# One-hots built over the limits of units, other unit limits for the listed nodes, and a conditional scatter group, in a four-layer graph network with residual and layer norm

**Profiler page.** One profiled execution on the slowest core, in us unless ns is written; L12 is line 12 of the kernel. 1 busy time (PEld: TensorE's weight loads), 2 busy tenths in 40 slices (PEclk: granted clock), 3 DMA queues, 4 the chain that ended last, 5 costly groups with the idle time before them and its releaser, 6 DMA issues.

```text
span 1024.2 us, 13421 instructions
## 1 busy us (share of the span) xinstructions
PE 462.8 (45%) x2853; PEld 343.8 (34%) x2876; DVE 698.9 (68%) x2449; ACT 497.8 (49%) x1322; POOL 719.3 (70%) x660
## 2 busy tenths in 40 slices
PE   3343663776765899988726300550046661000000
PEld 2342553554443566654415200440035451000000
DVE  6995888788766787667477586659479963798000
ACT  6552765666563667566532155624474640366200
POOL 6674777677771777777767387748777774777775
PEclk9565665656665899999966555675557766555555
DMA  6799569499999476755567389957999982653110
GB/s 181 235 289 271 148 151 295 118 330 318 318 311 339 167 242 230 235 200 190 197 199 248 121 205 298 344 184 191 300 301 349 316 275 56 198 165 134 52 51 32
DMA packets 224614, 224.90 MB, mean 220 GB/s; under 512 B 19218, under 2 KB 206475, under 8 KB 224495
## 3 DMA queue, kind: packets, MB, share of 16 engines
q1 hardware_dynamic: 193551, 153.22, 48.3%
q0 software_dynamic: 26624, 44.81, 16.3%
q10 hardware_dynamic: 4320, 25.56, 6.2%
HBM read 117.11 MB, written 132.74 MB: 244 GB/s over the span
## 4 chain that ended last, share of the span: by engine, by line
DVE 24%; POOL 20%; DMA 16%; issue 12%; PE 11%; ACT 6%; SPq 6%; DVEq 2%; ACTq 1%; POOLq 0%
POOL G L674 6%; POOL out_rows L713 5%; SPq L491 4%; POOL part_rows L687 4%; POOL x_and_z_of_nodes L657 4%; DVE area L1040 3%; DMA G<-part_rows,s0r 3%; DMA x_and_z_of_nodes<-area,sum_rows 3%; DMA area<-src_low_rows 3%; ACT area L814 2%; DMA G<-part_rows,previ 2%; DMA area<-x_and_z_of_nodes 2%; PE hp L2071 2%; DVE AC L1605 2%; POOL EC L706 2%
## 5 line engine op out<-in xcount | busy, mean ns | idle before, releaser
L645 POOL DMA_INDIRECT G<-x_in,srci x196 | 214.1, 1092 | 90.4 <-issue 55.4
L657 POOL DMA_INDIRECT x_and_z_of_nodes<-area,sum_rows x144 | 145.6, 1011 | 70.7 <-ACT area L814 39.0
L842 ACT ACTIVATE area<-area,AC 128x128 f32<-128x128 f32 x299 | 117.5, 479 | 44.4 <-DVE AC L1627 44.4
L782 ACT ACTIVATE UT<-segp,UT 128x1 f32 x168 | 44.0, 262 | 126.9 <-PE segp L1830 93.1
L674 POOL DMA_INDIRECT G<-part_rows,s0r x70 | 82.5, 1178 | 24.6 <-issue 17.7
L814 ACT ACTIVATE area<-hp,zero,inv 128x512 f32<-128x512 f32 x72 | 53.3, 778 | 63.2 <-DMA x_and_z_of_nodes<-area,sum_rows 48.0
L706 POOL DMA_INDIRECT EC<-x_and_z_of_nodes,idx x60 | 63.7, 1062 | 28.1 <-issue 16.5
L2065 PE MATMUL segp<-ZERO 128*128 128x390 f16 (+1 forms) x34 | 15.1, 444 | 148.5 <-DVE EC L1647 148.5
L1830 PE MATMUL segp<-SX,G 128*128 128x128 f32 x336 | 79.3, 425 | 3.3 <-ACT SX L768 3.3
L1830 PEld LDWEIGHTS segp<-SX,G 128*128 128x128 f32 x336 | 72.9, 325 | 3.5 <-ACT SX L768 3.5
L713 POOL DMA_INDIRECT out_rows<-UT,idx x60 | 59.1, 986 | 18.3 <-issue 17.7
(11 more groups left out here) (469 smaller groups left out, 1468.7 us busy)
## 6 DMA issues: line engine op xcount, KB each, us to landing
part_rows<-area SPq DMA_DIRECT2D x36, 768.0 KB
area<-x_and_z_of_nodes SPq DMA_DIRECT2D x30, 832.0 KB, 7.2
x_and_z_of_nodes<-ZERO SPq DMA_DIRECT2D x24, 1024.0 KB
x_and_z_of_nodes<-x_in SPq DMA_DIRECT2D x24, 1024.0 KB
area<-x_in SPq DMA_DIRECT2D x23, 832.0 KB, 7.7
out_rows<-area ACTq DMA_DIRECT2D x23, 832.0 KB, 5.4
part_rows<-ZERO SPq DMA_DIRECT2D x14, 768.0 KB, 11.1
area<-src_low_rows SPq DMA_DIRECT2D x28, 224.0 KB
```

Of the source, the lines that this page charges most:

```text
L645: g.indirect_dma_start(G[:, slot, 0:D], None, x, bass.IndirectOffsetOnAxis(ap=srci[:, c:c + 1].bitcast(u32), axis=0), bounds_check=last_no ...
L657: g.indirect_dma_start(XZ2, bass.IndirectOffsetOnAxis(ap=sum_rows[:, c:c + 1], axis=0), HS3[:, b, j, 3 * D:4 * D], None, bounds_check=last ...
L842: last = a.activation(XLS[b][:, k], XLS[b][:, k], ACT.Identity, bias=shift[:, b, r:r + 1], scale=rs[:, b, r:r + 1])
```

**Old kernel.**

| what | value |
|---|---|
| median of three runs | 1026.16 us (1024.44 to 1027.6) |
| the profiled execution's own time | 1026.18 us |
| span of the profile | 1024.2 us |
| busy TensorE / VectorE / ScalarE / GpSimd | 462.8 / 698.9 / 497.8 / 719.3 us |
| mean granted TensorE clock, share of full speed | 0.666 |
| scatters of the product stage (L657) | 144, 1011 ns mean |
| gathers of round 3 (L674, `s0r`) | 70, 1178 ns mean |
| final gathers (L706) and final scatters (L713) | 60 and 60, 1062 and 986 ns mean |

**Task.**

```python
def _edge_conv(x, src, dst, edge_attr, W, b, denom):
    msg = jnp.concatenate([x[src], edge_attr], axis=1) @ W + b
    s = jax.ops.segment_sum(msg, dst, num_segments=x.shape[0])
    return s / denom[:, None]
...
h = _edge_conv(x, src, dst, edge_attr, W0, b0, denom)
outputs = [h]
for W, b in ((W1, b1), (W2, b2), (W3, b3)):
    cat = jnp.concatenate(outputs, axis=1)
    z = _edge_conv(cat, src, dst, edge_attr, W, b, denom)
    outputs.append(z)
return outputs[-1]
...
x = _layernorm(x + _L0_gnn_ref(...), axis=-1)
```

**Modification.** The number of second scatter groups that hold any row is counted early on VectorE and stored beside the other counts; GpSimd skips the second group of a step when it holds none, and SyncE waits for as many as ran. In a round, a unit no longer builds its own first four groups if a unit ran before it; the unit before has built four groups beyond its limit. The limits of the listed nodes' units are 58, 60, 66, 76 and on in place of 60, 70, 80, 90, and batches of ten blocks are counted per unit, since limits need no longer be multiples of ten.

```diff
-LUNITS = (0, 60, 70, 80, 90, 110, 130, 150, 170, T)
+LUNITS = (0, 58, 60, 66, 76, 90, 110, 140, 170, T)
...
+LBATCH = [[(lo, min(LB, end - lo)) for lo in range(first, end, LB)] for first, end in zip(LUNITS[:-1], LUNITS[1:])]
+LFIRST = [sum(map(len, LBATCH[:u])) for u in range(len(LBATCH) + 1)]
+LSTARTS = {b[0]: LFIRST[u] + i for u, own in enumerate(LBATCH) for i, b in enumerate(own)}
...
             # SyncE
-            for b in (0, 1):
-                e.wait_ge(scat[b], n_s * 64)
+            e.wait_ge(scat[0], n_s * 64)
+            e.sem_inc(s["tick_sp"], 1)
+            n_half = e.value_load(counts[0:1, 12:13], min_val=0, max_val=CIT)
+            with e.If(n_half > 0):
+                e.wait_ge(scat[1], n_half * 64)
                 e.sem_inc(s["tick_sp"], 1)
+            e.sem_inc(s["tick_sp"], 1)
...
             # GpSimd
+            def scatter_group(q):
+                for j in range(CG):
+                    c = q * CG + j
+                    e.wait_ge(s["p_act"], c + 5)
+                    g.indirect_dma_start(XZ2, bass.IndirectOffsetOnAxis(ap=sum_rows[:, c:c + 1], axis=0), HS3[:, q % 2, j, 3 * D:4 * D], None,
+                                         bounds_check=last_sum, oob_is_err=False).then_inc(scat[q % 2], 16)
+
             def scatter_step(i):
-                    for b in (0, 1):
-                        q = i * 2 + b
-                        for j in range(CG):
...
+                scatter_group(2 * i)
+                with e.If(n_half > i):
+                    scatter_group(2 * i + 1)
+                e.sem_inc(s["pool_tick"], 1)
+            n_half = e.value_load(counts[0:1, 12:13], min_val=0, max_val=CIT)
             nested(e, n_s, 0, CIT, scatter_step)
...
             def last_rows(lo, hi):
                 for b in range(2 * lo, 2 * hi):
-                    if b % LB == 0:
-                        e.wait_ge(s["y_normed"], b // LB + 1)
+                    if b in LSTARTS:
+                        e.wait_ge(s["y_normed"], LSTARTS[b] + 1)
...
             # VectorE
+            link(v.tensor_scalar(cf[:, 4:5], cf[:, 0:1], -float(CG * P), None, ALU.add))
+            loop_steps(cf[:, 4:5], 2 * CG * P, 12, 0)
             loop_steps(cf[:, 0:1], 2 * CG * P, 0, 1)
...
             def round_(k, count, groups):
                 def unit(u):
                     lo, hi = ROUND_UNITS[k][u] // 2, ROUND_UNITS[k][u + 1] // 2
-                    for g in range(lo, hi + LAG):
-                        if g < hi:
+                    for g in range(lo + LAG if u else lo, hi + LAG):
+                        if g < CT // 2:
                             build_ones(k, g)
                         o = g - lo - LAG
                         if o >= 0:
```

More of the change, by code:

```diff
@@ L192, in gnn_kernel @@
         cf = sb("cf", [P, 8], f32)
-        counts = sb("counts", [P, 12], i32)
+        counts = sb("counts", [P, 13], i32)
         ut_ = sb("unit_table", [P, 10 * NU], f32)
@@ L650, in _ @@
             e.wait_ge(s["sc_ready"], 1)
-            def scatter_step(i):
-                    for b in (0, 1):
-                        q = i * 2 + b
-                        for j in range(CG):
[L655 to L658, removed]
+            def scatter_group(q):
[4 more added lines that the diff above has]
+                                         bounds_check=last_sum, oob_is_err=False).then_inc(scat[q % 2], 16)
+            def scatter_step(i):
+                scatter_group(2 * i)
[3 more added lines that the diff above has]
+            n_half = e.value_load(counts[0:1, 12:13], min_val=0, max_val=CIT)
             nested(e, n_s, 0, CIT, scatter_step)
@@ L858, in sqrt_batch, with norm_batch @@
                 a.activation(sd_l[:, b, 0:n], dev_l[:, b, 1, 0:n], ACT.Sqrt, bias=eps[:, 0:1]).then_inc(s["y_sd"], 1)
-            def norm_batch(t, n):
+            def norm_batch(t, lo, n):
                 b = t % 2
@@ L863, in norm_batch @@
                 for r in range(n):
-                    own = own_row(t * LB + r, W1)
+                    own = own_row(lo + r, W1)
                     last = a.activation(own, own, ACT.Identity, bias=shift_l[:, b, r:r + 1], scale=rs_l[:, b, r:r + 1])
@@ L868, in l_unit @@
             def l_unit(u):
-                ts = [(lo // LB, min(LB, T - lo)) for lo in range(LUNITS[u], LUNITS[u + 1], LB)]
-                for i, (t, n) in enumerate(ts):
+                ts = [(LFIRST[u] + i, lo, n) for i, (lo, n) in enumerate(LBATCH[u])]
+                for i, (t, _, n) in enumerate(ts):
                     sqrt_batch(t, n)
@@ L1724, in scale_rows, with stats_batch @@
                         rest_done()
-            def stats_batch(t, n):
+            def stats_batch(t, lo, n):
                 b = t % 2
-                for q in range(t * LB // 2, (t * LB + n) // 2):
+                for q in range(lo // 2, (lo + n) // 2):
                     r = q % WRING
@@ L1736, in stats_batch @@
                     v.tensor_tensor(own, own, LZ[:, 2 * r:2 * r + 2, 0:D], ALU.add).then_inc(s["z_added"], 1)
-                    if q == t * LB // 2:
+                    if q == lo // 2:
                         norm_pending()
-                e.wait_ge(s["z_added"], (t * LB + n) // 2)
+                e.wait_ge(s["z_added"], (lo + n) // 2)
                 for r in range(n):
-                    last = v.bn_stats(stat_l[:, b, r, :], own_row(t * LB + r, W1))
+                    last = v.bn_stats(stat_l[:, b, r, :], own_row(lo + r, W1))
                 lnk(last)
@@ L1749, in stats_batch, with shift_batch @@
                 v.scalar_tensor_tensor(out=var, in0=vs, scalar=1.0 / D, in1=df, op0=ALU.mult, op1=ALU.add).then_inc(s["y_var"], 1)
-            def shift_batch(t, n):
+            def shift_batch(t, _, n):
                 b = t % 2
@@ L1757, in last_rows @@
             def last_rows(lo, hi):
-                ts = [(b // LB, min(LB, T - b)) for b in range(2 * lo, 2 * hi, LB)]
-                for i, (t, n) in enumerate(ts):
-                    stats_batch(t, n)
+                u = LUNITS.index(2 * lo)
+                ts = [(LFIRST[u] + i, at_, n) for i, (at_, n) in enumerate(LBATCH[u])]
+                for i, (t, at_, n) in enumerate(ts):
+                    stats_batch(t, at_, n)
                     if i:
```

**Estimate beforehand.** GpSimd's queue of indirect transfers was taken to bound the kernel in two of the three places changed. The terms 4 + 4.5 + 4.5 - 1 = 12 us gave 1014 us, range 1007 to 1021 us.

**Effect.** Run time went down by 0.72%.

The kernel takes 1018.63 us (median of four runs, 1017.87 to 1021.91) against 1026.88 us of the kernel before (median of four). The ratio is 0.9928 with a 95% interval from 0.9899 to 0.9958: faster by about 7 to 8 us, where 12 us were forecast.

What follows compares the result with a forecast made beforehand.

Steps and rivals of the forecast that it cites:

- The scatter group: Product stage: four empty scatters fall away, 5.2 us, of which 4 us counted because rounds still wait for the products' last store.
- The one-hots over the limits: Rounds: building over unit limits spares TensorE's waits, about 1.5 us in each of rounds 1, 2 and 3; 4.5 us.
- The listed units: Tail: first limit 58 spares two gathers and two scatters, 5.2 us, 0.7 perhaps lost waiting for dense rows; 4.5 us.
- The early count: Early on VectorE: the added count costs five small dependent operations, 1 us if exposed.
- The way to a slower kernel: GpSimd's queue: new condition in 18 steps at 0.9 us each costs 16 us, kernel 1030 us; slower given 0.03.

**Why the prediction was right in direction and range, and too large.**

The main cause of the measured gain (ratio 0.9928, 7 to 8 us of 1027) is two of the three parts: TensorE no longer waits for one-hots at the units' limits near each round's end, and two final gathers and two final scatters fall away. With the one-hots built over the units' limits alone the kernel took 1020.26 us against 1025.6 us (ratio 0.9956), with the new limits of the listed units alone 1022.49 us against 1027.02 us (0.9954), and with these two and without the scatter group 1019.21 us against 1027.02 us (0.993), the same as the whole change. The range held because it was wide; one of its three gains did not come at all.

**The scatter group: forecast 4 us, measured none.** That four scatters fall away was right: 140 ran instead of 144. The step that failed is the one that put the last scatters on the path to round 1, with only the last store of products behind them. With the scatter group alone the kernel took 1026.47 us against 1025.6 us (0.9988 to 1.0036). What the traces show in its place is a path through VectorE: it prepares the list that the rounds read, and once the list is ready, GpSimd's sequencer reads seven counts one after another before it can issue the first gather. In all eight traces the first read starts within 0.1 us of the list's end, also where up to three scatters have still to start, so the scatters hold nothing there. Before the change the list was ready at 526.14 us, the reads began at 526.2 us and the gather at 531.29 us; after it the list was ready at 530.9 us, the reads began at 531.0 us and the gather at 536.24 us, while the distance from the last scatter to the gather grew from 5.2 to 10.5 us.

Shortening that path was tried by replacing the list's last part, the search for the counts of units, by constants written early. The search took 3.7 us of VectorE in the kernel before; without it the kernel took 1026.48 us against 1025.6 us, and together with the scatter group it took 1024.03 us (0.9964 to 1.0004), which does not exclude zero. In both traces some of the reads took up to 0.9 us instead of 0.3, which lost about 1 us; where the rest went stays open, and so does what a shorter list is worth.

The chain of waits before had put the reads behind the last scatter, which started at 526.11 us, and not behind the list, which was ready 0.03 us later on another engine; the chain of waits after goes from the list to the reads.

**The one-hots over the limits: forecast 4.5 us, measured 4.5 us** (2.5 to 6.6 by the interval; 4.9 inside the traces). The mechanism was right, but that the sum came out is luck: its split was not right, and two errors cancel. Rounds 1 and 2 gave more than the 1.5 us each that were forecast: from the last gather's start to the last add, 2.5 and 1.7 us less. In round 1 the idle of 1.58 us went, and the last group ran at a faster clock: before, TensorE's granted clock stood at 0.50 of full speed to the round's end, the lower of its levels of 1.2 and 2.4 GHz; after, without the idle, it rose within the last two groups. Windows of the kernel before, then of the kernel after, over the round's last four microseconds (clock in the third column from the right):

```profile
576.00:578.00 2.00, 2.00 (x11) 1.93 (x10) 0.63 (x2) 0.00 (x0) 0.00 (x0) 0.50 0.11 16
578.00:580.00 2.00, 0.49 (x3) 0.19 (x1) 0.63 (x2) 0.00 (x0) 0.00 (x0) 0.50 0.00 0
```

```profile
576.00:578.00 2.00, 2.00 (x12) 1.72 (x10) 1.22 (x5) 0.00 (x0) 0.00 (x0) 0.65 0.28 31
578.00:580.00 2.00, 1.29 (x9) 0.97 (x8) 1.58 (x7) 0.00 (x0) 0.00 (x0) 1.00 0.14 20
```

The last group's products took 1.94 us before and 1.16 us after. That the idle alone held the clock down is argued, not shown: of the five kernels measured that have the idle, three kept 0.50 to the end of round 1, and in two the clock rose within the last group, which then took 1.57 and 1.63 us. The Trainium skill, page "TensorE: Matmul & The Clock Gate", section "Part 1: The HAM clock gate (the "warmup" mystery)", says that the throttled clock is the default and that activity releases it; these rows agree, with 0.50 behind the idle and up to 1.00 after two groups without one. Round 3 gave only 0.7 us where 1.5 us were forecast, although idles of 1.58 and 1.87 us went: the last group then waited 1.23 us for the last gather to land, since GpSimd's gathers had been back to back. The forecast had named that bound and sized it too lightly. That spare builds at a round's end would cost nothing held: the last add of round 1 starts 0.3 us after TensorE's last products before and after.

**The listed units: forecast 4.5 us, of 5.2 us saved 0.7 lost; measured 3.4 us inside the trace** (4.7 by the time, 2.3 to 7.2 by its interval). The reading that the last two of 60 blocks were empty, from 30 GB/s in the last 25 us, was right: with the new limits alone the indirect queue moved the same 44.81 MB. The term that was mis-sized is the loss to the wait for the last dense rows, 1.8 us and not 0.7: GpSimd stood 2.2 to 2.3 us instead of 0.3 us before its first final scatter in all three kernels with 58 blocks. Its wait for the dense stores ended at 937.5 us, and the scatters began at 938.32 us. Before the change that wait had ended at 938.1 us, while the first final scatter came only at 939.80 us, behind the gathers. So the dense rows were the next limit, about 0.9 us behind the gathers; of the 2.6 us that two gathers take only this much was saved, and the two scatters in full.

**The early count: forecast 1 us lost, none seen.** Its five operations take 1.0 us of VectorE, from 22.2 us of the kernel after. The last of the 196 gathers of source rows started at 311.0 to 311.9 us in the three kernels with it and at 309.8 to 312.6 us in the five without.

**The way to a slower kernel: did not come.** A cost of 0.9 us per step for the new condition would have made the mean pitch of the scatters about 1.45 us; it was 1.35 us with the condition and 1.34 us without. The gap of 0.90 us that the chain labels "issue" at a step is no stop of GpSimd's transfers: around it scatters started at 500.21 and 501.59 us, with 0.31 us between the end of one and the start of the next.

The sum by the runs, 4.5 us by time and 3.4 us inside the trace, is 0 + 4.5 + 3.4 us, 7.9 us, against 12 us forecast.

**What to carry to other kernels.**

Before work is taken off an engine whose last instruction lies on the chain of waits, look at what else the consumer waits for and when that was ready: here a list on VectorE was ready 0.03 us after the last scatter had started, the sequencer of GpSimd was waiting for the list and not for its own transfers, and four scatters less were worth nothing. Measure the distance from each possible releaser to the first consumer in both traces; the one whose distance stays constant sets the start. Look at the instructions between the two as well: here seven reads of counts, one after another, stand for some 5 us between list and gather. Where a pipeline is drained at a loop's limit, building ahead over the limit is worth the idle that the drain leaves, with a faster clock for the last group where the idle had kept it low, minus what the next queue (here the gathers) does not allow.

**What the runs showed of the hardware that was not expected.**

An indirect DMA that moves nothing costs GpSimd as much as a full one. In the kernel before, the ten last scatters took 982 to 984 ns each, the two empty ones at the end among them, and taking two gathers and two scatters away left the queue's 44.81 MB unchanged. The Trainium skill, page "DMA: Bandwidth & Descriptors", section "Latency and other measured facts", gives about 1 us to the first byte on this path and lays it to the emission work of GpSimd's cores. The 0.98 us that a transfer without bytes keeps GpSimd busy is of that size; no run here measures the first byte.

A condition around four indirect transfers, taken 17 times, did not lengthen their pitch (1.35 us with it, 1.34 us without).

GpSimd's sequencer runs ahead of the transfers that it has queued: with the counts written early it began to read them at 526.7 us, while three scatters had still to start, the last at 530.06 us. A read of a count took 0.28 to 0.29 us at best, 0.55 us from one to the next, and up to 0.91 us in single cases.
